# Audio tower block on one core: linear and token terms made inside their own stage, two banks normalised together, head products begun sooner

### What is the reference?

```python
# h: [16, 128, 64] after a strided depthwise convolution, a norm and a PReLU
def attn(x):                                     # x = layernorm(h)
    v = (x @ wqv_w.T + wqv_b).reshape(b, t, 3 * h, d)
    q, vf, vb = v[:, :, :h], v[:, :, h:2*h], v[:, :, 2*h:]
    k = x[:, :, None, :] * wk[None, None]
    a = -sum_w |q[b,s,h,w] - k[b,t,h,w]| / sqrt(w)        # L1 distances, [b, s, t, h]
    a = softmax(concat([a, 0], axis=1), axis=1)[:, :t]
    bf = einsum('bsdh,bshw->bdhw', a, vf)
    bb = einsum('bdsh,bshw->bdhw', a, vb)
    o = (bf + bb).sum(axis=2).reshape(b, t, d)
    y = (o * sigmoid(1.702 * o)) @ fanin_w.T + fanin_b
    return x + y
h = h + attn(layernorm(h))
h = h + ffn(layernorm(h))     # router over 6 experts, top 2, three small layers each
```

### Which lines change?

Every group's linear term is now made in its own stage: `linear_rows(S)` at set 7, `save_rows(S)` at set 8, `linear_part(S)` at set 11, where before it was made for S + 1 at sets 11 and 13 and between the stages. The first set of a stage starts the sums of its banks in its place. `weigh_x` and `save_xw` run once per group; the constant product with `sum_bq` is made once, kept in SBUF, and added by VectorE. Banks 0 and 1 are normalised together at set 4. Some sets' fourth piece moves between ScalarE and VectorE. In the head, ten constant products start after the first memset and two follow the first `sum_tokens`, in place of eight after the fifth memset.

```diff
         def act_pieces(S, k):
-            four = {0: (...), 1: (12, 14), 5: (0, 9, 10, 12, 14), 7: (0, 9, 10, 11, 12, 13)}
-            if k in four.get(S, (0, 9, 12, 14)):
+            four = {0: (...), 1: (12, 14), 3: (0, 9, 12, 13), 5: (0, 9, 10, 12, 13),
+                    7: (0, 9, 10, 11, 12, 13)}
+            if k in four.get(S, (0, 12, 13, 14)):
 ...
 # ScalarE
                     if S == 0:
-                        if k == 15:
-                            save_rows(1, 4)
 ...
-                        if S + 1 < NG and k == (14 if S == 6 else 13):
-                            save_rows(S + 1, side(S, 3))
+                        if k == 8:
+                            save_rows(S, side(S, 1))
 ...
 # VectorE
-            def save_xw(n):
-                b = EARLY[n]
-                dve.wait_ge(xw_psum[n], 1)
-                nc.vector.tensor_copy(flat(neg_xw[:, b, :]), xw_psum_of(n)).then_inc(xw_ready[n], 1)
+            def save_xw(G):
+                dve.wait_ge(xw_psum, G + 1)
+                if G == 0:
+                    step(nc.vector.tensor_copy(xw_bias[:], xw_bias_psum))
+                else:
+                    dve.wait_ge(o_done, G)
+                nc.vector.tensor_tensor(neg_xw[:, BG * G:BG * G + BG, :],
+                                        xw_psum_of(G).rearrange("p (b h) -> p b h", b=BG),
+                                        xw_bias[:].unsqueeze(1).to_broadcast([P, BG, NH]), ALU.add).then_inc(xw_ready, 1)
 ...
-            def normalise(G, j):
-                hs = slice(2 * j, 2 * j + 2)
-                at = 2 * (4 * G + j)
-                dve.wait_ge(e_ready, 4 * G + j + 1)
-                nc.vector.tensor_scalar(den1[:, hs, :], den[:, hs, :], 1.0, None, ALU.add).then_inc(norm_step, 1)
-                dve.wait_ge(norm_step, at + 1)
-                nc.vector.reciprocal(rden[:, hs, :], den1[:, hs, :]).then_inc(norm_step, 1)
-                dve.wait_ge(norm_step, at + 2)
-                nc.vector.tensor_tensor(A[:, hs, :, :], A[:, hs, :, :], ...
+            def normalise(G, first, end):
+                hs = slice(2 * first, 2 * end)
+                dve.wait_ge(e_ready, 4 * G + end)
+                step(nc.vector.tensor_scalar(den1[:, hs, :], den[:, hs, :], 1.0, None, ALU.add))
+                step(nc.vector.reciprocal(rden[:, hs, :], den1[:, hs, :]))
+                for j in range(first, end):
+                    hs = slice(2 * j, 2 * j + 2)
+                    nc.vector.tensor_tensor(A[:, hs, :, :], A[:, hs, :, :], ...
 ...
-                        if k in (2, 4, 6, 8):
-                            normalise(S - 1, k // 2 - 1)
+                        if k in (4, 6, 8):
+                            normalise(S - 1, k // 2 - 1 if k > 4 else 0, k // 2)
 ...
-                            if S in (2, 4, 6):
-                                save_xw(S // 2 + 1)
+                            save_xw(S)
 ...
 # TensorE
-            def weigh_x(n):
-                ...
-                nc.tensor.matmul(to, ones[0:C, :], sum_bq[0:C, :].unsqueeze(1).to_broadcast([C, size(b), NH]),
-                                 start=False, stop=True, skip_group_check=True).then_inc(xw_psum[n], 1)
+            def weigh_x(G):
+                to = xw_psum_of(G)
+                if G == 0:
+                    nc.tensor.matmul(xw_bias_psum, ones[0:C, :], sum_bq[0:C, :], start=True, stop=True, ...)
+                for b in range(BG):
+                    ins = nc.tensor.matmul(to[:, b * NH:(b + 1) * NH], XT[0:C, BG * G + b, :], wk8[0:C, :], start=False, ...)
+                ins.then_inc(xw_psum, 1)
 ...
 # distances: the first set starts the sums
-                                               ..., start=False,
+                                               ..., start=(S > 0 and k == 0 and hd % 2 == 0),
 ...
-            pe.wait_ge(pool_step, 5)
-            keep_busy(7, 8)
+            pe.wait_ge(pool_step, 1)
+            keep_busy(7, 10)
+            pe.wait_ge(pool_step, 5)
             sum_tokens(0, 0)
+            keep_busy(7, 2)
             convolve(1, 0, 1)
 ...
+                        if k == 7:
+                            pe.wait_ge(at_ready, 4 * (S - 1) + 2)
+                            linear_rows(S, side(S, 1))
 ...
                             if k == 8:
                                 pe.wait_ge(at_ready, 4 * (S - 1) + 3)
+                                pe.wait_ge(row_ready, S + 1)
                                 project_q(S + 1, 0, side(S, 1))
 ...
                                 project_q(S + 1, 1, side(S, 1))
+                                weigh_x(S)
 ...
-                        if S + 1 < NG and k == (12 if S == 6 else 11):
-                            pe.wait_ge(at_ready, 4 * S)
-                            ...
-                            linear_rows(S + 1, side(S, 3))
+                        if k == 11:
+                            pe.wait_ge(row_ready, S + 1)
+                            linear_part(S)
 ...
                 elif S + 1 < NG:
                     pe.wait_ge(v_ready, 2 * S + 2)
-                    linear_part(S + 1)
```

More of the change, by code:

```diff
@@ L122, in build @@
         neg_xw = sb("neg_xw", [P, NB, NH])
+        xw_bias = sb("xw_bias", [P, NH])
         abs_wk = sb("abs_wk", [P, NH])
@@ L203, in build @@
         XT_BANK = (1, 7, 3, 7, 7)
-        XW_BANK, XW_AT = 4, (0, 2 * NH, T, T + 4 * NH, T)
+        XW_BANK = 4
         def conv_psum(n):
@@ L217, in xt_psum_of, with xw_psum_of @@
             return ps[:, XT_BANK[n], 0:size(EARLY[n]) * T]
-        def xw_psum_of(n):
-            return ps[:, XW_BANK, XW_AT[n]:XW_AT[n] + size(EARLY[n]) * NH]
+        xw_bias_psum = ps[:, XW_BANK, 0:NH]
+        def xw_psum_of(G):
+            return ps[:, side(G) if G else XW_BANK, GC:GC + BG * NH]
         FAN_BANK, X2T_BANK, RH_BANK, LOGIT_BANK, CWT_BANK = (3, 1, 4), (7, 2, 4), (7, 2, 4), (3, 2, 4), (3, 4, 4)
@@ L241, in build @@
         xn_ready, xt_psum, xt_ready = sem("xn_ready"), sem("xt_psum"), sems("xt_ready", 5)
-        neg_x_ready, xw_psum, xw_ready = sems("neg_x_ready", 5), sems("xw_psum", 5), sems("xw_ready", 5)
+        neg_x_ready, xw_psum, xw_ready = sems("neg_x_ready", 5), sem("xw_psum"), sem("xw_ready")
         bqn_ready = sem("bqn_ready")
@@ L248, in build @@
         bank_done = sem("bank_done")
-        e_ready, norm_step, a_ready = sem("e_ready"), sem("norm_step"), sem("a_ready")
+        e_ready, a_ready = sem("e_ready"), sem("a_ready")
         tp_ready, at_ready = sem("tp_ready"), sem("at_ready")
@@ L275, in act_pieces @@
                 return ((0, 1), (2, 1))
-            four = {0: (1, 2, 4, 5, 7, 8, 10, 11, 13, 14), 1: (12, 14), 5: (0, 9, 10, 12, 14), 7: (0, 9, 10, 11, 12, 13)}
-            if k in four.get(S, (0, 9, 12, 14)):
+            four = {0: (1, 2, 4, 5, 7, 8, 10, 11, 13, 14), 1: (12, 14), 3: (0, 9, 12, 13), 5: (0, 9, 10, 12, 13),
+                    7: (0, 9, 10, 11, 12, 13)}
+            if k in four.get(S, (0, 12, 13, 14)):
                 return ((0, 1), (1, 1), (2, 1), (3, 1))
@@ L442, in exps @@
                 if j == 0:
-                    act.wait_ge(xw_ready[n_of(G)], 1)
+                    act.wait_ge(xw_ready, G + 1)
                     if G:
@@ L812, in pieces @@
                 piece.then_inc(dve_set, 1)
-            def normalise(G, j):
-                hs = slice(2 * j, 2 * j + 2)
-                at = 2 * (4 * G + j)
-                dve.wait_ge(e_ready, 4 * G + j + 1)
-                nc.vector.tensor_scalar(den1[:, hs, :], den[:, hs, :], 1.0, None, ALU.add).then_inc(norm_step, 1)
-                dve.wait_ge(norm_step, at + 1)
-                nc.vector.reciprocal(rden[:, hs, :], den1[:, hs, :]).then_inc(norm_step, 1)
-                dve.wait_ge(norm_step, at + 2)
-                nc.vector.tensor_tensor(A[:, hs, :, :], A[:, hs, :, :],
-                                        rden[:, hs, :].unsqueeze(3).to_broadcast([P, 2, BG, T]),
-                                        ALU.mult).then_inc(a_ready, 1)
+            def normalise(G, first, end):
[5 more added lines that the diff above has]
+                    hs = slice(2 * j, 2 * j + 2)
+                    nc.vector.tensor_tensor(A[:, hs, :, :], A[:, hs, :, :],
+                                            rden[:, hs, :].unsqueeze(3).to_broadcast([P, 2, BG, T]),
+                                            ALU.mult).then_inc(a_ready, 1)
             def save_o(G):
@@ L1019, in _ @@
                         if k == 13:
-                            save_xw(1)
                             save_xw(0)
@@ L1107, in _ @@
             for j in range(3):
-                normalise(NG - 1, j)
+                normalise(NG - 1, j, j + 1)
             first_relu(1)
-            normalise(NG - 1, 3)
+            normalise(NG - 1, 3, 4)
             router_in(1)
@@ L1183, in transpose_x @@
                 ins.then_inc(xt_psum, 1)
-            def weigh_x(n):
[L1186 to L1191, removed]
```

(37 more changed lines are left out.)

### What did one profiled run look like?

The page is one execution under the profiler, slowest core; times in us unless marked ns, Lnnn a source line. Parts: engine busy times, 40 slices in busy tenths (PEclk is TensorE's granted clock), DMA queues, the critical chain, the costliest instruction groups (busy, mean ns, idle before and its releaser), DMA issues.

```text
span 621.0 us, 21638 instructions
## 1 busy us (share of the span) xinstructions
PE 609.6 (98%) x9689; PEld 370.6 (60%) x9689; DVE 552.3 (89%) x1070; ACT 538.1 (87%) x801; POOL 23.8 (4%) x33
## 2 busy tenths in 40 slices
PE   8999999999999999999999999999999999999997
PEld 8655655655566656655556655655566656665643
DVE  5989999999998889989998899899997889799655
ACT  2999969999988989898987999898988989898673
POOL 2001002000100000000300000001000000001000
PEclk9999999999999999999999999999999999999999
DMA  6000000000000000000000000000000000000001
GB/s 228 3 3 2 2 3 2 2 2 3 2 2 2 3 2 3 2 2 3 2 3 2 2 3 2 2 2 3 4 2 2 1 3 4 2 2 2 2 1 35
DMA packets 3644, 5.44 MB, mean 9 GB/s; under 512 B 2400, under 2 KB 2912, under 8 KB 3424
## 3 DMA queue, kind: packets, MB, share of 16 engines
q1 hardware_dynamic: 2832, 2.65, 1.3%
q10 hardware_dynamic: 720, 1.41, 0.7%
HBM read 3.54 MB, written 0.52 MB: 7 GB/s over the span
## 4 chain that ended last, share of the span: by engine, by line
PE 76%; DVE 17%; ACT 5%; issue 1%; POOL 0%; DVEq 0%; ACTq 0%; POOLq 0%
PE ps L1229 54%; DVE D L389 12%; PE ps L1269 5%; ACT D L388 4%; PE ps L1199 2%; PE ps L1257 2%; PE ps L1207 2%; PE ps L1249 1%; PE ps L1374 1%; PE ps L1326 1%; PE ps L1160 1%; DVE V L837 1%; PE ps L1212 1%; PE ps L1343 1%; PE ps L1219 1%
## 5 line engine op out<-in xcount | busy, mean ns | idle before, releaser
L1229 PE MATMUL ps<-D,hot 128*32 128x256 f32 x8064 | 448.6, 380 | 2.8 <-DVE D L389 1.4
L1229 PEld LDWEIGHTS ps<-D,hot 128*32 128x32 f32 x8064 | 257.6, 110 | 183.9 <-issue 18.5
L388 ACT ACTIVATE D<-qn,neg_x 128x1024 f32<-128x1024 f32 x211 | 223.2, 1141 | 3.2 <-PE ps L1229 2.9
L388 ACT ACTIVATE D<-xc,neg_x 128x1024 f32<-128x1024 f32 x206 | 218.5, 1143 | 3.6 <-PE ps L1229 3.4
L389 DVE TENSOR_SCALAR D<-xc,neg_x 128x1024 f32<-128x1024 f32 x306 | 206.9, 747 | 0.8
L389 DVE TENSOR_SCALAR D<-qn,neg_x 128x1024 f32<-128x1024 f32 x301 | 203.5, 747 | 1.6 <-PE ps L1229 1.2
L449 ACT ACTIVATE A<-ps,neg_xw 128x128 f32<-128x128 f32 x128 | 44.9, 363 | 4.7 <-PE ps L1249 3.4
L455 ACT ACTIVATE AT<-ps 128x512 f32<-128x512 f32 x32 | 19.1, 597 | 19.7 <-PE ps L1257 19.6
L837 DVE TENSOR_TENSOR V<-ps,row 128x512 f32<-128x512 f32 x32 | 20.0, 682 | 7.0 <-PE ps L1207 7.0
L449 ACT ACTIVATION_READ_ACCUMULATOR A<-ps,neg_xw 128x1 f32 x128 | 26.0, 203 | 0.0
L1269 PE MATMUL ps<-AT,V 128*64 128x128 f32 x256 | 25.7, 279 | 0.0
(11 more groups left out here) (185 smaller groups left out, 320.8 us busy)
## 6 DMA issues: line engine op xcount, KB each, us to landing
const<-cols SPq DMA_DIRECT2D x1, 1035.0 KB, 12.1
const<-cols ACTq DMA_DIRECT2D x1, 640.0 KB, 9.3
xc<-x_t SPq DMA_DIRECT2D x1, 520.0 KB, 8.8
row<-rows ACTq DMA_DIRECT2D x1, 512.0 KB, 12.3
out<-D SPq DMA_DIRECT2D x4, 128.0 KB, 2.0
xc<-x_t SPq DMA_DIRECT2D x2, 130.0 KB, 2.4
xc<-x_t SPq DMA_DIRECT2D x1, 260.0 KB, 6.4
row<-rows ACTq DMA_DIRECT2D x1, 149.0 KB, 6.6
```

The costliest lines, as they stand in the source:

```text
L388: return nc.scalar.activation(dst, qn[S % 2][:, :, b, :], ACT.Relu, bias=minus_x)
L1229: ins = nc.tensor.matmul(R(S)[32 * g:32 * g + 32, hd, :], hot[:, hd, at:at + 32], D[:, n % SLOTS, g, hd * GC:(hd + 1) * GC], start=False, ...
```

### How long did it take before?

| what | value |
|---|---|
| median time, three runs | 620.95 us |
| the profiled execution: its time / its span | 622.79 us / 621.0 us |
| TensorE (PE) busy | 609.6 us, 98% of the span |
| VectorE (DVE) busy | 552.3 us, 89% |
| ScalarE (ACT) busy | 538.1 us, 87% |
| `distances`, PE L1229 | 448.6 us, 8064 instructions |
| pieces, ACT L388 / DVE L389 | 441.7 us / 410.4 us |
| granted TensorE clock | 1.00 |

### Did it help?

New time over old: 1.0026, so close to no change.

| what | before | after |
|---|---|---|
| median time, 22 runs each | 621.24 us (620.69 to 622.92) | 623.42 us (621.69 to 626.47) |
| ratio | | 1.0026, 95% interval 1.0015 to 1.0037 |
| the profiled execution: its time / its span | 622.79 / 621.0 us | 625.44 / 623.6 us |
| TensorE busy | 609.6 us | 608.4 us |
| VectorE / ScalarE busy | 552.3 / 538.1 us | 550.5 / 537.7 us |

The kernel is slower by 0.26% by this ratio (the two medians differ by 2.2 us, 0.35%), though every compute engine but GpSimd is busy for a little less. So the loss is waiting, or a slower clock. In the kernel after, L1234 is `distances`, L1255 the last distances, L1243 the constant products of the head, L1196 the products of `weigh_x`, L1204 `project_q`, L1212 `project_v`, L1224 `linear_part`, L1332 `first_layer`; L394 makes pieces on VectorE and L393 on ScalarE; L783 is `save_xw`, L845 `save_v`.

The account below looks back on a forecast made before the run. TensorE was taken to bound the kernel, busy 609.6 of 621.0 us. The sum 620.95 - 0.8 + 1.2 - 0.9 = 620.45, with a little for freer ScalarE in stage 1, gave 620.3 us, range 618.0 to 622.4.

Parts of the forecast that it names:

- The step that failed: TensorE's work: five constant products with sum_bq become one, 0.8 us less; linear_rows and linear_part keep their number and only move.
- The linear term: Stages 1, 2, 4 and 5: without linear_part ahead, TensorE arrives sooner and waits more for VectorE, plus 1.2 us.
- Waits for ScalarE: Set 9: ScalarE makes three pieces instead of four, so TensorE's waits for it go; 0.9 of 1.3 us taken back.
- The constant products: TensorE: one product with sum_bq instead of five; four fewer worth at most 0.9 us, taken as 0.8 us.
- The head: Kernel start: twelve products instead of eight take 1.9 us more, offset by 0.9 us earlier start and faster pace; 0.
- Its way to slower: Four stages: full 1.1 us each returns as VectorE waits, head costs 0.9 us; 623.9 us. Slower by over 0.3%: chance 0.13.
- Four stages at 0.6 us: Stages 1, 2, 4 and 5: some 0.6 us more waiting in each, plus 2.0 us at worst, 1.2 taken.

### Why was the prediction wrong?

It said 620.3 us, from 618.0 to 622.4, most likely no change beyond 0.3%; measured were 623.42 us against 621.24 us. In what follows, the head is all that stands before the first `distances` on TensorE; it ends at 21.84 to 25.21 us in the five traces, so traces are compared by the part from there to the end of the span.

**The step that failed: it counted the token products and did not look at their new place.** The step was that one constant product instead of five takes 0.8 us off TensorE; where the token products (`weigh_x`) and their store (`save_xw`) now stand it put at nothing, without a reason. But in stage 7, the last, the change puts the products behind set 12 on TensorE, and their store ahead of the pieces of set 14 on VectorE. VectorE, which makes most of the pieces that `distances` adds up, was a whole set ahead of TensorE there; it now stood 4.28 us for the products, made the last pieces late, and TensorE stood 3.16 us in the last distances. This is the main cause of the measured outcome: with these products alone moved from set 12 to set 10, the kernel took 618.83 us, 0.4% under the kernel before and inside the predicted range, and its part behind the head was 4.7 us shorter; with two such late products and a copy of them added to the kernel before, it took 626.61 us against 621.07 us. It could have been read beforehand: VectorE had ended its pieces of set 13 at 562.77 us in the trace of before, while TensorE was still in set 12 (from 560.97 us, 3.66 us long), with `project_v` of 1.13 us to come ahead of the products.

**A wait here costs more than its length.** After it TensorE's granted clock fell to 0.50, 1.2 GHz, for about 3 us: the last 48 records of the first two banks' last distances took 4.48 us, where in the trace of before, at a granted clock of 1.00, 48 such records took 2.80 us (from 571.45 us on, after a short wait for VectorE). So the clock took about 1.7 us. The 22 runs of the changed kernel say the same: the lowest time with a mean clock of 1.000 is 621.69 us, and with 0.997 it is 623.39 us. Wait and clock are 3.16 + 1.7 = 4.9 us, of which the move to set 10 gave back 4.7 us. In the 10 of 22 runs whose mean clock stayed at 1.000 the products' place still costs 3.0 us (621.69 against 618.69 us, the lowest times). The Trainium skill, "TensorE: Matmul & The Clock Gate", section "Part 1: The HAM clock gate", says that the array's clock is halved when the engine has been idle and that activity releases it; by that rule the trace agrees, with 0.50 after the wait and 1.00 in the same stretch when the wait was gone.

**The linear term: the mechanism was right, the size was half.** The prediction took 1.2 us more waiting for VectorE, because TensorE, without the linear products (`linear_part`) between two stages, arrives sooner at the next stage's sets. With the term moved, TensorE waits at set 6 of stages 4 and 5, where it did not wait before (0.32 and 0.19 us), and at their set 7 longer than before (0.67 us in both, before 0.50 and 0.59 us). With the linear term put back where it was (and the token products after set 10), the part behind the head was 2.5 us shorter. TensorE's waits for pieces were 4.4 us with the term moved and 0.6 us with it back. Of the difference of 3.8 us, 1.3 us came back as less work: the product for the rows costs 0.63 us where it stood (143.58 to 144.21 us in the trace of before, ahead of distances) and 0.52 us behind the transposes (121.05 to 121.57 us in the trace after), 0.8 us in seven stages; the other 0.5 us was not located. So the 1.15 us of linear products between two stages was not lost time: while TensorE was in them, VectorE and ScalarE gained ground. That it is this place, and not that of the rows' product, which went back with it, was not tried apart.

**Waits for ScalarE: right in direction, too small.** The prediction took back 0.9 us, because set 9's fourth piece no longer goes to ScalarE. All 1.3 us of such waits are gone after the change, and with the linear term back (and the token products after set 10) all waits for pieces were 0.6 us, where the kernel before had 2.7 us. How much of those 2.1 us is the moved pieces and how much the joint normalisation was not tried apart.

**The constant products: too small.** It took 0.8 us off for four constant products fewer. In stage 0 the token products took 1.36 us before (72.06 to 73.42 us) and 0.69 us after (72.00 to 72.69 us); in a stage that had them before, four batches took 1.23 us (492.48 to 493.71 us), and now two batches take 0.43 us. That is 5.05 us before (1.36 + 3 x 1.23) and 3.70 us after (0.69 + 7 x 0.43), 1.35 us less, if every stage is like the one read.

**The head: right, as far as the traces tell.** It was put at 0; the first distances begins at 23.90 us before and at 23.83 us after in the two profiled executions. But the same new head ended at 21.84, 23.83 and 25.21 us in three traces, so the nearness of two single traces is in part luck. The head of before ended at 22.12 us in the trace of the kernel with the two late products added, 0.28 us more than the shortest of the new ones.

**What was luck.** The ratio of 1.0026 lies within the 0.3% that the prediction held most likely, but not by its sum: a gain of 4.5 us and losses of 2.5 and 4.7 us cancelled. Its way to slower, which it ended at 623.9 us, came near the measured 623.42 us without the late products in it. Its terms, 4.4 us of waits and 0.9 us for the head, add up to about 624.5 us; of the waits 3.0 us came (from 1.4 to 4.4 us for VectorE), and of the 0.9 us the traces show nothing. Four stages at 0.6 us are also 2.4 us and not the 2.0 us that it wrote.

The account, by the part behind the head, from one trace of each kernel: all of the change but its two misplacements takes 4.5 us off (597.1 to 592.6); the linear term's place adds 2.5 us (to 595.1); the late products of stage 7 add 4.7 us (to 599.8). The net is 2.7 us longer, and the medians differ by 2.2 us.

### What carries over to other kernels?

When a change moves a producer, read it in every stage, and in the exceptional last one above all: for each new wait compare the producer's end with the time at which the waiting engine arrives, in the trace of before. An instruction stream is in order, so a tiny store that waits holds back all that stands behind it; the cost is not the store's (0.17 us here) but that of the lead it destroys. And work of the bottleneck engine that stands where its suppliers need to catch up is no loss: moving it elsewhere can give the time back as waits, as the linear term did here.

### What did the runs show of the hardware?

In the traces a pause of TensorE of 3.16 us was followed by a granted clock of 0.50, in the changed kernel and in the kernel before with the two late products. By the mean clock this came in all 4 runs of the latter (0.995 to 0.997), but in only 12 of 22 runs of the changed kernel, whose program has the same late products in each; the single pauses of up to 0.67 us inside the stages lowered nothing that the rows show.

The head's length differs from run to run with the same instructions. Convolution products of the head, first in the changed kernel with the token products of stage 7 after set 10, then with the linear term back in its old place as well (start us, us, what):

```profile
7.40 1.19 PE L1166 MATMUL ps<-A,xc 128*128 128x128 f32 x8
...
13.40 0.44 PE L1187 MATMUL ps<-const,xn2x 128*128 128x128 f32 x2 [0.85 <-DVE xn2x L754]
```

```profile
8.86 2.06 PE L1168 MATMUL ps<-A,xc 128*128 128x128 f32 x8
...
16.76 0.44 PE L1189 MATMUL ps<-const,xn2x 128*128 128x128 f32 x2 [0.85 <-DVE xn2x L756]
```

The same eight records take 1.19 us in one run and 2.06 us in the other, and the transposes come 3.4 us apart, though both kernels have the same products in the head. The granted clock is 1.00 for both stretches, so here the length of the products tells more than that column. Spans of kernels that differ by less than half a per cent are best compared from a point behind the head.
